# A transformer layer on eight cores: x tiles 13 to 15 turned by DMA, first V products in two halves, and reorderings at four places

### What is the reference?

```python
x = x + attn(layernorm(x))       # q, k, v = h @ wq.T, h @ wk.T, h @ wv.T; causal softmax; out @ wo.T
x = x + ffn(layernorm(x))        # (silu(h @ w_gate.T) * (h @ w_up.T)) @ w_down.T
```

### What does the change do?

- First stage: `turn(n)` for n = 5 to 12 stands inside the product of tile n - 1, ahead of its last 4 of 16 matmuls. Tiles 13 to 15 are not turned by TensorE and copied by ScalarE but by a DMA transpose from `htm` into `h1`. Between the products of tiles 12 and 13 stand the first 8 matmuls of the second-column products of tiles 0 to 3, the other 8 come after tile 15; tiles 13 to 15 use the banks 5, 6 and 7. VectorE's statistics stand half before and half after the normalisation of the tile before; ScalarE's deviations are asked for earlier.
- Output weights: 12 and 13 are requested ahead of the wait for the last turned probabilities, 14 ahead of an x load.
- First FFN job: the plain up product of chunk 1, first half, stands behind the job's two cross products; the vector work follows that order.
- Last FFN job: no seed. Twice m and the cross sums are added to the residual by VectorE, and TensorE's last two products go to psB without accumulating onto it.

```diff
     turn(4)
     for t, p in ((3, 0), (0, 1), (1, 1), (2, 1), (3, 1)):
         v_pair(t, p)
-    v_tile(4, 0)
-    for n in range(5, NKT):
+    for n in range(5, 13):
+        v_tile(n - 1, 0, 0, 12)
         turn(n)
-        v_tile(n, 0)
-    for t in range(NKT):
+        v_tile(n - 1, 0, 12, NKT)
+    v_tile(12, 0)
+    for t in range(4):
+        v_tile(t, 1, 0, 8)
+    for t in range(13, NKT):
+        v_tile(t, 0)
+    for t in range(4):
+        v_tile(t, 1, 8, NKT)
+    for t in range(4, NKT):
         v_tile(t, 1)
...
+    def v_bank(t, g):
+        return bank(k, t - 8 if t >= 13 and g == 0 else t % 4)
+
+    def v_tile(t, g, lo=0, hi=NKT):
+        if lo > 0:
+            pass
+        elif t >= 13 and g == 0:
+            pe.wait_ge(k.a_t, 52)
+            pe.wait_ge(k.d_ht[t - 13], 16)
...
     def norm(n):
         dve.wait_ge(k.a_rs, n + 1)
-        if n >= 2:
+        if n == 15:
+            dve.wait_ge(k.d_ht[0], 16)
+        elif n >= 2:
             dve.wait_ge(k.p_t, 4 * (n - 1))
...
         if n + 1 < NKT:
-            stats(n + 1)
+            stats_half(n + 1, 0)
         norm(n)
+        if n + 1 < NKT:
+            stats_half(n + 1, 1)
...
     turn_copies(4)
-    for t in range(4):
+    v_tile_copy(0)
+    deviation(5)
+    for t in range(1, 4):
         v_tile_copy(t)
-    deviation(5)
+    deviation(6)
...
+    for n in range(13, NKT):
+        sp.wait_ge(k.v_norm, n + 1)
+        sp.dma_start_transpose(out=h1_tile(n), in_=sb["htm%d" % (n % 2)][:, :]).then_inc(k.d_ht[n - 13], 16)
...
     pool.wait_ge(k.d_pt[5], 16 * NH)
-    for of in range(4, 12):
+    for of in range(4, 14):
         wob_load(of)
     for i in range(NQ):
         pool.wait_ge(k.d_pt[i], 16 * NH)
+    wob_load(14)
     xr_load(7)
-    for of in range(12, 16):
-        wob_load(of)
+    wob_load(15)
...
+    plain(0, 0)
+    plain(0, 1)
+    plain(1, 0)
+    pe.wait_ge(k.v_add, 32)
+    for i in range(4, 8):
+        pe.wait_ge(k.d_h2[i], 16)
+    for f in (2, 3):
+        plain(f, 0)
+        plain(f, 1)
...
             product(n, cross + 1, s[:, 0, :, :], right["b11"])
+        if n == 0:
+            plain(1, 1)
         if n > 0:
-            pe.wait_ge(k.v_post, n_post(n - 1, "seed"))
+            pe.wait_ge(k.v_post, n_post(n - 1, "seed") if n < NJ else n_post(NJ - 2, "r22"))
...
-            product(n - 1, 5, w_block(k, n - 1, 1), rights(n - 1)["t7"], True)
+            product(n - 1, 5, w_block(k, n - 1, 1), rights(n - 1)["t7"], n < NJ)
...
+        elif name == "twice":
+            own = bass.AP(sb["r%d" % r_of(unit)], 0, [[2 * QR, 128], [QR + 512, 2], [1, 512]])
+            more = bass.AP(sb["m"], 0, [[512, 128], [0, 2], [1, 512]])
+            dve.wait_ge(k.a_post, n_act(j, "keep"))
+            dve.wait_ge(k.v_post, n_post(j - 1, "r22"))
+            dve.tensor_tensor(own, own, more, AOP.add).then_inc(k.v_post, 1)
+        elif name in ("fill11", "fill22"):
...
+            dve.tensor_tensor(part, bank(k, 2 * (j % 2) + first), part, AOP.add).then_inc(k.v_post, 1)
```

More of the change, by code:

```diff
@@ L187, in _posts @@
             order += [(n - 1, name) for name in CROSS[JOBS[n - 1][0]] if n - 1 in DEFERRED]
-        if n < NJ:
+        if n == NJ - 1:
+            order += [(n, name) for name in ("twice", "rx", "fill11", "fill22")]
+        elif n < NJ:
             order.append((n, "seed"))
@@ L364, in build_nc @@
         k.d_wva = sems("d_wva", 8)
+        k.d_ht = sems("d_ht", 3)
         k.d_wq = sem("d_wq")
@@ L510, in v_pair @@
             mm.then_inc(k.p_va[0], 1)
-    def v_tile(t, g):
-        if t >= 4:
+    def v_bank(t, g):
[6 more added lines that the diff above has]
+            pe.wait_ge(k.d_ht[t - 13], 16)
+        elif t >= 4:
             pe.wait_ge(k.a_va if g == 0 else k.v_va, t - 3)
         elif g == 1:
-            pe.wait_ge(k.a_va, 13 + t)
-        for c in range(NKT):
-            if g == 0 and c % 4 == 0:
+            pe.wait_ge(k.a_va, 13 if t == 0 else 9 + t)
+        for c in range(lo, hi):
+            if g == 0 and t < 13 and c % 4 == 0:
                 pe.wait_ge(k.a_t, 4 * t + c // 4 + 1)
@@ L522, in v_tile @@
             right = sb["wva1"][:, c, :] if g == 1 else bass.AP(sb["wva0"], c * 256, [[8192, 128], [4096, 2], [1, 256]])
-            mm = pe.matmul(bank(k, t % 4), h1[:, c, t * 128:(t + 1) * 128],
+            mm = pe.matmul(v_bank(t, g), h1[:, c, t * 128:(t + 1) * 128],
                            right, start=(c == 0), stop=(c == NKT - 1))
-        mm.then_inc(k.p_va[g], 1)
+        if hi == NKT:
+            mm.then_inc(k.p_va[g], 1)
     pe.wait_ge(k.d_eye, 16)
@@ L585, in pe_program @@
         pe.wait_ge(k.v_vt, 4 * p + 3)
+        if p == 0:
+            pe.wait_ge(k.a_va, 16)
         v_product(5, sb["vt_d"], sb["vb21"])
@@ L678, in work @@
             k_chunk(h + 1, at - 4)
-    pe.wait_ge(k.a_t, 64)
     q_chunk(0, 0)
@@ L744, in pe_program, with plain @@
     h2 = sb["h2"]
[L745 to L751, removed]
+    def plain(f, up):
+        hc, hf = PLAIN[f]
+        pe.wait_ge(k.d_pw[2 * hc + up], 16)
         for c in range(NKT):
-            mm = pe.matmul(bank(k, 2 * f), sb["pg%d" % hc][:, c, :],
+            mm = pe.matmul(bank(k, 2 * f + up), sb[("pu%d" if up else "pg%d") % hc][:, c, :],
                            h2[:, c, hf * 512:(hf + 1) * 512], start=(c == 0), stop=(c == NKT - 1))
[L755 to L761, removed]
+        mm.then_inc(k.p_u if up else k.p_g, 1)
+    pe.wait_ge(k.v_add, 28)
+    for i in range(4):
+        pe.wait_ge(k.d_h2[i], 16)
[4 more added lines that the diff above has]
+    for i in range(4, 8):
+        pe.wait_ge(k.d_h2[i], 16)
+    for f in (2, 3):
+        plain(f, 0)
+        plain(f, 1)
     def product(n, b, left, right, more=False):
@@ L794, in rights @@
                 "t1": summed(0), "t6": summed(1), "t7": summed(2)}
-    pe.wait_ge(k.v_hid, 2)
+    pe.wait_ge(k.v_hid, 1)
     for n in range(NJ + 1):
@@ L807, in pe_program @@
                 pe.wait_ge(k.v_post, n_post(n - 2, CROSS[JOBS[n - 2][0]][0]))
+            elif n == 1:
+                pe.wait_ge(k.v_hid, 4)
             pe.wait_ge(k.v_sum, 3 * n + 1)
@@ L817, in pe_program @@
                 pe.wait_ge(k.d_htr[2], 32)
-            product(n - 1, 5, w_block(k, n - 1, 1), rights(n - 1)["t7"], True)
+            product(n - 1, 5, w_block(k, n - 1, 1), rights(n - 1)["t7"], n < NJ)
             if n - 1 == GATE1:
                 pe.wait_ge(k.d_htr[1], 32)
-            product(n - 1, 4, w_block(k, n - 1, 2), rights(n - 1)["t6"], True)
+            product(n - 1, 4, w_block(k, n - 1, 2), rights(n - 1)["t6"], n < NJ)
         if n < NJ:
@@ L856, in stats, with stats_half @@
     def stats(n):
-        dve.wait_ge(k.d_x[n % 5], 16 * (n // 5 + 1))
-        for q in range(4):
+        stats_half(n, 0)
+        stats_half(n, 1)
+    def stats_half(n, half):
+        if half == 0:
+            dve.wait_ge(k.d_x[n % 5], 16 * (n // 5 + 1))
+        for q in (2 * half, 2 * half + 1):
             dve.bn_stats(col(C_ST + 24 * (n % 2) + 6 * q, 6),
                          sb["xt%d" % (n % 5)][:, q * 512:(q + 1) * 512]).then_inc(k.v_st, 1)
-        aggregate(n)
+        if half == 1:
+            aggregate(n)
     def norm(n):
         dve.wait_ge(k.a_rs, n + 1)
-        if n >= 2:
+        if n == 15:
+            dve.wait_ge(k.d_ht[0], 16)
+        elif n >= 2:
             dve.wait_ge(k.p_t, 4 * (n - 1))
@@ L916, in v_keys @@
             dve.wait_ge(k.p_vs, 7 * (p - 1) + (4, 6, 6, 7)[i])
+        if p >= 6 and i == 0:
+            for t in ((0,), (1, 2))[p - 6]:
+                dve.wait_ge(k.d_ht[t], 16)
         if i == 0:
@@ L1083, in plain_hid @@
         hc, hf = PLAIN[f]
-        dve.wait_ge(k.p_u, f + 1)
+        dve.wait_ge(k.p_u, (1, 4, 2, 3)[f])
         dve.wait_ge(k.a_silu, f + 1)
@@ L1188, in post @@
                               AOP.mult).then_inc(k.v_post, 1)
+        elif name == "twice":
[5 more added lines that the diff above has]
+        elif name in ("fill11", "fill22"):
+            first = name == "fill11"
+            part = bass.AP(sb["r%d" % r_of(unit)], 0 if first else QR + 512, [[2 * QR, 128], [1, 512]])
+            dve.wait_ge(k.p_m, n_m(j, "m4"))
+            dve.wait_ge(k.v_post, n_post(j, "twice"))
+            dve.tensor_tensor(part, bank(k, 2 * (j % 2) + first), part, AOP.add).then_inc(k.v_post, 1)
         else:
@@ L1191, in post @@
             rows, gap = (5 * QR, 4 * QR) if r == 1 else (2 * QR, QR)
+            if j == NJ - 1 and name != "rx":
+                dve.wait_ge(k.v_post, n_post(j, "fill22"))
             if JOBS[j][0] == "second":
@@ L1213, in dve_program @@
     dve.tensor_tensor(sb["t6"][:, :, :], b11, b12, AOP.add).then_inc(k.v_t, 1)
-    plain_hid(1)
[L1215 to L1222, removed]
+    dve.tensor_tensor(sb["t7"][:, :, :], b21, b22, AOP.add).then_inc(k.v_t, 1)
+    plain_hid(2)
+    weight_sums(0)
+    dve.wait_ge(k.p_u, 3)
+    dve.tensor_tensor(b12, b12, b22, AOP.subtract).then_inc(k.v_t, 1)
+    plain_hid(3)
```

(25 more changed lines are left out.)

### What does the profiler show before the change?

One profiled execution on the slowest core, in us unless ns is written; L12 is line 12 of the kernel. 1 busy time (PEld: TensorE's weight loads), 2 busy tenths in 40 slices (PEclk: granted clock), 3 DMA queues, 4 the chain that ended last, 5 costly groups with the idle time before them and its releaser, 6 DMA issues.

```text
span 1996.1 us, 27670 instructions; the slowest of 8 cores (1990.3 to 1996.1 us)
## 1 busy us (share of the span) xinstructions
PE 1962.4 (98%) x9726; PEld 933.9 (47%) x9726; DVE 1241.3 (62%) x1620; ACT 438.5 (22%) x721; POOL 262.9 (13%) x500
## 2 busy tenths in 40 slices
PE   6999999999999999999999999999999999999999
PEld 4544445555555554444444444444444444444444
DVE  5726657777777756765556666555555555557664
ACT  3600124444444420111111111000111111110000
POOL 0200000000000020111111111111111111111110
PEclk9999999999999999999999999999999999999999
DMA  9899647687779999688888966888955555559873
GB/s 250 208 135 110 86 105 134 124 138 124 134 123 130 121 144 182 116 119 121 121 119 125 162 88 127 170 171 194 180 88 85 85 85 88 89 85 203 179 159 84
DMA packets 317526, 264.06 MB, mean 132 GB/s; under 512 B 244816, under 2 KB 244944, under 8 KB 314064
## 3 DMA queue, kind: packets, MB, share of 16 engines
q0 software_dynamic: 68736, 155.22, 52.0%
q1 hardware_dynamic: 248656, 107.08, 25.1%
HBM read 326.21 MB, written 40.89 MB: 184 GB/s over the span
## 4 chain that ended last, share of the span: by engine, by line
PE 93%; DMA 4%; DVE 1%; issue 1%; SPq 1%; ACT 1%; POOL 0%; DVEq 0%; ACTq 0%; POOLq 0%
PE psA L765 32%; PE psB L765 16%; PE psW L620 11%; PE psW L765 8%; PE psW L610 5%; PE psA L523 5%; PE psW L654 3%; PE psA L554 3%; PE psA L639 2%; PE psW L730 1%; PE psB L554 1%; PE psA L730 1%; DMA wob<-wob_t 1%; DMA pt<-p 1%; PE psW L668 1%; PE psB L639 1%
## 5 line engine op out<-in xcount | busy, mean ns | idle before, releaser
L1178 DVE TENSOR_TENSOR psB<-m,psA 128x1024 f32<-128x1024 f32 x94 | 115.5, 1229 | 311.8 <-PE psA L765 311.8
L620 PE MATMUL psW<-h,wk 128*128 128x512 bf16 x1024 | 230.2, 379 | 0.0
L765 PE MATMUL psA<-h,s 128*128 128x512 bf16 x992 | 224.2, 379 | 0.0
L765 PE MATMUL psB<-t,a 128*128 128x512 bf16 x816 | 186.4, 379 | 0.0
L765 PE MATMUL psA<-h,a 128*128 128x512 bf16 x752 | 170.0, 379 | 0.0
L1317 ACT ACTIVATE p<-psA,stats 128x1280 bf16<-128x1280 f32 (+1 forms) x64 | 105.4, 1648 | 230.4 <-DVE stats L993 230.4
L620 PEld LDWEIGHTS psW<-h,wk 128*128 128x128 bf16 x1024 | 100.2, 98 | 117.6
L765 PEld LDWEIGHTS psA<-h,s 128*128 128x128 bf16 x992 | 97.1, 98 | 117.0
L1168 DVE TENSOR_TENSOR psW<-m,psA 128x512 f32<-128x512 f32 x94 | 65.4, 696 | 137.6 <-PE psA L765 133.6
L1373 ACT COPY m<-psW 128x512 f32<-128x512 f32 x94 | 55.1, 586 | 416.7 <-DVE r L1207 170.2
L765 PE MATMUL psW<-t,s 128*128 128x512 bf16 x560 | 133.6, 379 | 1.1 <-DVE psW L1168 1.1
(11 more groups left out here) (194 smaller groups left out, 2612.0 us busy)
## 6 DMA issues: line engine op xcount, KB each, us to landing
a<-wg_t POOLq DMA_DIRECT2D x124, 256.0 KB, 7.7
a<-wd_t POOLq DMA_DIRECT2D x96, 256.0 KB, 8.4
xt<-xkv SPq DMA_DIRECT2D x16, 1024.0 KB, 8.2
a<-wu_t POOLq DMA_DIRECT2D x64, 256.0 KB, 8.1
r<-x2t SPq DMA_DIRECT2D x16, 1024.0 KB, 12.1
xr<-xkv POOLq DMA_DIRECT2D x16, 512.0 KB, 8.0
x2t<-piece SPq DMA_DIRECT2D x128, 64.0 KB, 8.5
x2t<-r SPq DMA_DIRECT2D x8, 1024.0 KB, 12.4
```

Source lines behind the costliest of these rows:

```text
L620: mm = pe.matmul(bank(k, b), sb["wk"][:, cc, :], h1[:, cc, c * 512:(c + 1) * 512], start=(cc == 0), stop=(cc == NKT - 1))
L765: mm = pe.matmul(bank(k, b), left[:, c, :], right(c), start=(c == 0 and not more), stop=(c == 7), skip_group_check=more)
L1178: dve.tensor_tensor(k.psB[:, :], twice, cross, AOP.add).then_inc(k.v_post, 1)
```

### How fast was the old version?

| | before |
|---|---|
| time, median of 3 runs | 1997.78 us (1997.36 to 1999.84) |
| profiled execution, its own time | 1997.62 us |
| its span on the slowest core (core 7) | 1996.1 us; all cores 1990.3 to 1996.1 us |
| TensorE busy (weight loads apart) | 1962.4 us, 98% |
| VectorE, ScalarE, GpSimd busy | 62%, 22%, 13% |
| granted TensorE clock | 0.9 or more in all 40 slices |
| DMA busy in the first five slices of 49.9 us | tenths 9 8 9 9 9 |
| the chain that ended last | TensorE 93%, DMA 4%, others 1% or less |

### What was expected?

TensorE, 98% busy and 93% of the chain of waits, was taken as the bound. 3.6 + 1.2 - 1.5 + 2.2 + 1.1 + 1.7 = 8.3 us, plus about half a microsecond, gave 1997.8 - 8.8 = 1989.0 us, range 1984.5 to 1995.5.

### Did it help?

The edit cost 2.9% of the run time.

The change made the kernel 2.9% slower: 2055.75 and 2059.25 us, a ratio of 1.029 to the kernel before (95% interval 1.0266 to 1.0313). The prediction was 1989.0 us.

A forecast was written before the change was run, and what follows sets the result against it.

The forecast's parts named there:

- the landing time: First stage: a turned transfer takes 8.5 us, so tile 13 lands at 91.1 us, in time, and tile 15 at about 101 us.
- the term of 1.5 us: First stage: tile 15 lands at about 101 us where TensorE wants it at 99.4 us, about 1.5 us lost.
- The way to the other side: First stage: full DMA engines stretch turned transfers to 15 us, second V weights late, about 2002 us; slower by over 0.2% 0.07.
- The other terms: Single waits of TensorE removed: 2.2 us at the output weights, 1.1 us in the first FFN job, 1.7 us in the last.
- The gain of 8.8 us: Whole kernel: 8.3 us on TensorE's path plus about half a microsecond from earlier deviations, 1997.8 to 1989.0 us.
- the seed (1.7 us): Last FFN job: TensorE's wait for the seed goes as its additions leave the path, 1.7 us saved.
- the first FFN job (1.1 us): First FFN job: a plain product now covers a wait of TensorE, 1.1 us saved.
- A turn placed inside a product: First stage, tiles 5 to 12: hides TensorE's wait of 0.15 us for ScalarE's copies, about 1.2 us saved in all.
- The third wait for a normalised tile near the start: First stage, tiles 5 and 6: ScalarE's deviations asked for earlier save about half a microsecond.
- The 2.2 us for the output weights: Output weights: two are requested before the last turned probabilities, so TensorE's wait goes, 2.2 us saved.
- The second half of `h2`: FFN: it is wanted one product (3.45 us) earlier, with no new wait expected.
- 3.6 us saved: First stage: tiles 13 to 15 are no longer turned by TensorE, 3 x 1.2 = 3.6 us saved.

### Why was the prediction wrong?

I predicted 1989.0 us, 0.4% faster, and the kernel became 2.9% slower. The main cause: two of the three x tiles that DMA now turns landed 31.2 and 54.7 us after their issue (core 1), because weight loads and weight copies were in flight beside them, and TensorE waited 18.7 and 46.2 us. With the first K weights, the last V weights and the weight copies requested only after the last of these tiles had landed, and nothing else altered, the same transfers took 9.5, 4.3 and 4.6 us on the slowest core (at most 9.2 us on core 1) and the kernel 1992.27 us, 0.9946 of the kernel before (0.9929 to 0.9963). With only the copies requested later it took 2029.96 us (1.0131). With the three tiles turned by TensorE again it took 1995.58 us (0.9963).

- **The step that failed: the landing time.** I priced a turned transfer at 8.5 us, from one in the attention stage, and let tile 13 land at 91.1 us and tile 15 at 101 us, a loss of 1.5 us. Beside the traffic of the first stage tile 13's transfer took 31.2 us on core 1 and tile 15's 54.7 us (15.7 us on core 2), and the term of 1.5 us measured 64.9 us of waits. The profile before showed the DMA engines at 0.87 of the slice from 50 to 100 us and full in the next, and weights of 6.5 MB (as written, in bf16) and then 24 copies of 0.5 MB were requested there from 71 us on; one row from a different place couldn't carry the term.
- **What starts together with tile 15's transfer was not followed.** I had tile 15 wait for tile 13's buffer, and so let it be normalised late. I did not see that this normalisation, which starts the transfer, also lets GpSimd request the last V weights and 24 weight copies: at 92.4 us in the kernel before, and in the change at 111.1 us, half a microsecond after tile 15's transfer had been issued. The late landing of tile 13 moved both; as both wait for the same normalisation, the transfer would by the program's order have met this traffic without it too. Holding back the copies alone cut the second wait from 46.2 to 16.2 us on core 1.
- **The way to the other side named the mechanism and missed its size.** The prediction's strongest way to a slower kernel was that full DMA engines stretch the transfers: it had 15 us each and about 2002 us, with a chance of 0.07. It also had the second V weights late, wanted some 15 us earlier; no list of waits shows that. A mechanism that the profile's DMA row speaks for, with no row that bounds it, needed a far larger share and a range open upwards.
- **The clock added to the loss.** While TensorE stood still the granted clock fell to 0.50, the 1.2 GHz level, and the first 16 matmuls after each wait took 6.57 and 5.77 us instead of 3.62 us: 5.1 us that no wait counts.
- **The other terms, read without the late transfers.** The gain of 8.8 us (0.44%) that I summed up lies within the interval of the run with the loads held back (0.37 to 0.71%), but not term by term: that the sum comes out is in part luck. The waits for the seed (1.7 us) and in the first FFN job (1.1 us) vanished on all cores. A turn placed inside a product gained more than I said: two tiles of the change start at 69.39 and 73.74 us, 4.35 us a tile instead of 4.66 us, so 0.3 us each and not 0.15 us. The third wait for a normalised tile near the start vanished too, about 2 us where I had half a microsecond. The 2.2 us for the output weights were not gained: with the loads held back the slowest core still waited 4.1 us for them. What these later loads wait for I did not trace. The second half of `h2`, wanted one product earlier in the FFN, cost a single core 0.5 us in that run.
- **What the turn by DMA is worth** when it is not disturbed is the difference of two runs, 1995.58 us with the tiles turned by TensorE and 1992.27 us with the loads held back: 3.3 us, where I had 3.6 us saved less 1.5 us lost. The two intervals overlap, so this size is not settled.

The traces agree with the Trainium skill here, "DMA: Bandwidth & Descriptors", section "Issuing engines are not separate DMA queues": transfers started by different engines run on the same 16 DMA engines and interleave. From 85 to 105 us of core 1 they moved 534 packets of SyncE's transfer and 534 of GpSimd's loads, and tile 13's transfer took 31.2 us, against 9.2 us on the same core with the later loads held back.

What stays open: why the odd cores fare so much worse than the even ones (54.7 against 15.7 us for tile 15 on cores 1 and 2). Packets of loads that started from 114 to 118 us took 18 us each on core 1 and 0.76 us on core 2, so the DMA engines of core 1 were long taken by a few of them; that tile 15's transfer waited behind these fits the packet-for-packet turn seen for tile 13, but why they took so long no run shows. All cores run one program, and no run here gave the two kinds different traffic, so the part of a core's own loads and that of another core's loads were not told apart.

### What carries over to other kernels?

Work that is moved from a busy engine to DMA takes its price from the transfers in flight at that place; take the landing time from a row of that stage, or hold the other loads back until the transfer has landed, if they have slack. Here one wait in front of loads that were not urgent turned a loss of 2.9% into a gain of 0.5%. And ask what else the event that starts a transfer releases: here one normalisation started tile 15's transfer and, half a microsecond later, the last V weights and 24 copies beside it.

### What did the runs show of the hardware?

A turned transfer of 128 x 2048 elements took 4.3 to 4.6 us with the other loads landed or all but landed (cores 1 and 2, loads held back), 9.5 us with 1.5 MB of loads in flight, 31.2 us with the first K weights and three of the last V weight loads besides, and beside the last of these loads and the copies 15.7 to 18.3 us on the even cores and 40.8 to 56.3 us on the odd ones. In that last stretch the odd cores moved little. Busy time in the same 10 us (TensorE, its weight loads, VectorE, ScalarE and GpSimd, then TensorE's granted clock, DMA share and GB/s) of core 0:

```profile
120.00:130.00 10.00, 2.37 (x6) 0.87 (x7) 0.00 (x0) 0.00 (x0) 1.71 (x4) 0.50 1.12 241
```

and of core 1, whose turned transfer and copies were outstanding all that time:

```profile
120.00:130.00 10.00, 0.00 (x0) 0.00 (x0) 0.00 (x0) 0.00 (x0) 3.19 (x7) 0.60 0.21 23
```

Core 0 moved 241 GB/s and core 1 moved 23 GB/s; in the kernel before both moved 108 GB/s in these 10 us. The other cores of the change split the same way: 215 to 239 GB/s on cores 2, 4 and 6, 23 to 48 GB/s on cores 3, 5 and 7.

The share of 0.21 does not say that core 1's DMA engines were idle: it counts a packet's whole time where the packet starts, and packets that had started earlier were still under way. GpSimd's packets from 114 to 118 us (packets, MB, share of 16 engines), of core 1:

```profile
q0 software_dynamic: 21, 0.17, 591.6%
```

and of core 2:

```profile
q0 software_dynamic: 113, 1.08, 134.5%
```

The 21 packets on core 1 took 591.6% of 16 engines' 4 us, 378.6 us or 18 us each; the 113 on core 2 took 0.76 us each. With each packet's time spread over the time that it was under way, core 1's engines were full from 120 to 130 us as well (1.05). The Trainium skill, "HBM Reference", section "Specifications (TRN2)", says that the two cores of a pair share the bandwidth of their memory. Whether the even cores' traffic is what slowed the odd cores' packets, no run here shows.
